# Splitting the low part of each unit of probabilities between GpSimd and VectorE

## The edit

Every unit's low part is cut by columns. GpSimd makes the first 5/8 (3/8 in the last two heads), rounded down to a multiple of 64, and VectorE the rest; TensorE waits for both before it multiplies the unit with the values.

```diff
-ON_POOL = [(u % 10 not in (2, 5, 8) if u < (H - AHEAD) * NU else u % 5 in (1, 3)) for u in range(UT)]
-POOL_BEFORE = [sum(ON_POOL[:u]) for u in range(UT + 1)]
...
+POOL_SHARE = 5 / 8
+POOL_SHARE_LATE = 3 / 8
+
+def low_split(u):
+    share = POOL_SHARE if u < (H - AHEAD) * NU else POOL_SHARE_LATE
+    w = sum(QC - q0 for _, q0 in UNITS[u % NU][1])
+    return int(w * share) // 64 * 64, w
...
-                        if ON_POOL[u]:
-                            w = width(UNITS[u % NU][1])
-                            pool.wait_ge(exp_done, b * UT + u + 3)
-                            pool.tensor_tensor(p_lo[:, u % 4, 0:w], p32[:, u % 4, 0:w], p_hi[:, u % 4, 0:w],
-                                               ALU.subtract).then_inc(lo_pool, 1)
+                        cut, _ = low_split(u)
+                        pool.wait_ge(exp_done, b * UT + u + 3)
+                        pool.tensor_tensor(p_lo[:, u % 4, 0:cut], p32[:, u % 4, 0:cut], p_hi[:, u % 4, 0:cut],
+                                           ALU.subtract).then_inc(lo_pool, 1)
...
-                        if not ON_POOL[u]:
-                            w = width(UNITS[k][1])
-                            dve.wait_ge(exp_done, b * UT + u + 3)
-                            dve.tensor_tensor(p_lo[:, u % 4, 0:w], p32[:, u % 4, 0:w], p_hi[:, u % 4, 0:w],
-                                              ALU.subtract).then_inc(lo_dve, 1)
+                        cut, w = low_split(u)
+                        dve.wait_ge(exp_done, b * UT + u + 3)
+                        dve.tensor_tensor(p_lo[:, u % 4, cut:w], p32[:, u % 4, cut:w], p_hi[:, u % 4, cut:w],
+                                          ALU.subtract).then_inc(lo_dve, 1)
...
-                    if ON_POOL[u]:
-                        pe.wait_ge(lo_pool, pool_units(b, u) + 1)
-                    else:
-                        pe.wait_ge(lo_dve, dve_units(b, u) + 1)
+                    pe.wait_ge(lo_pool, b * UT + u + 1)
+                    pe.wait_ge(lo_dve, b * UT + u + 1)
```

## The computation

```python
q = (x @ Wq + bq).reshape(b, t, H, D)      # rotated by cos/sin, as k is
attn = jnp.einsum('bikgd,bjkd->bkgij', qg, k) * D ** (-0.5)
attn = jnp.where(causal, attn, jnp.finfo(dt).min)
p = jax.nn.softmax(attn.astype(jnp.float32), axis=-1).astype(dt)
out = jnp.einsum('bkgij,bjkd->bikgd', p, v).reshape(b, t, H * D)
return out @ Wo
```

## The kernel as it stood

| | |
|---|---|
| time, median of 3 runs | 3085.52 us (3085.17 to 3087.96) |
| the profiled execution, time / span | 3087.76 us / 3086.0 us |
| granted clock of TensorE, mean | 0.894 of full speed |
| busy over the span: TensorE, VectorE, GpSimd, ScalarE | 83%, 61%, 43%, 38% |
| low parts on GpSimd (L624), 424 instructions | 776.6 us busy |
| low parts on VectorE (L1111), 216 instructions | 313.7 us busy |
| maxima on VectorE (L1089), 1120 instructions | 609.9 us busy |

### Profiler output for the unedited kernel

One profiled execution on the slowest core, in us unless ns is written; L12 is line 12 of the kernel. 1 busy time (PEld: TensorE's weight loads), 2 busy tenths in 40 slices (PEclk: granted clock), 3 DMA queues, 4 the chain that ended last, 5 costly groups with the idle time before them and its releaser, 6 DMA issues.

```text
span 3086.0 us, 58576 instructions
## 1 busy us (share of the span) xinstructions
PE 2569.6 (83%) x21024; PEld 1445.9 (47%) x21048; DVE 1877.5 (61%) x2799; ACT 1186.9 (38%) x1718; POOL 1339.9 (43%) x873
## 2 busy tenths in 40 slices
PE   6478888888718999998966888888871799999898
PEld 4444555555404555534433355555540355553344
DVE  3558999998693333323535799999968433332353
ACT  1132565565443333322212255656543433332221
POOL 0035888887650000004732488888765100000365
PEclk9589999999858999968987999999986799997799
DMA  4222000000201111113542210000011011111343
GB/s 180 100 69 89 18 12 12 7 2 2 93 17 52 51 51 51 68 55 100 151 126 87 70 32 12 18 7 2 2 63 48 35 52 52 67 51 62 91 128 120
DMA packets 106779, 177.84 MB, mean 58 GB/s; under 512 B 15365, under 2 KB 61446, under 8 KB 104230
## 3 DMA queue, kind: packets, MB, share of 16 engines
q1 hardware_dynamic: 106246, 170.38, 17.0%
q10 hardware_dynamic: 288, 4.19, 0.3%
HBM read 109.39 MB, written 65.01 MB: 57 GB/s over the span
## 4 chain that ended last, share of the span: by engine, by line
PE 49%; POOL 24%; issue 15%; DVE 7%; ACT 2%; DMA 2%; DVEq 1%; POOLq 0%; SPq 0%; ACTq 0%
POOL p_lo L624 19%; PE ps L1603 11%; PE ps L1626 11%; PE ps L1704 4%; PE ps L1707 4%; PE ps L1705 4%; PE ps L1684 2%; PE ps L1683 2%; PE ps L1616 2%; PE ps L1443 1%; PE ps L1583 1%; POOL xf L647 1%; PE ps L1643 1%; PE ps L1381 1%; PE ps L1452 1%
## 5 line engine op out<-in xcount | busy, mean ns | idle before, releaser
L624 POOL TENSOR_TENSOR p_lo<-p 128x1024 f16<-128x1024 f32 (+2 forms) x424 | 776.6, 1854 | 172.6 <-ACT p L776 171.3
L776 ACT ACTIVATE p<-ps 128x1024 f32<-128x1024 f32 (+2 forms) x640 | 569.6, 895 | 334.5 <-PE ps L1516 331.1
L1089 DVE TENSOR_REDUCE row_max<-ps 128x1 f32<-128x512 f32 (+2 forms) x1120 | 609.9, 599 | 75.2 <-PE ps L1455 44.7
L684 POOL TENSOR_TENSOR o_th<-o_th,mu_l 128x512 f32<-128x512 f32 x128 | 195.2, 1551 | 1028.6 <-DMA o_th<-logits_scratch 1028.4
L1452 PE MATMUL ps<-k_stack,q_stack 96*128 96x512 f16 (+3 forms) x1280 | 391.8, 358 | 88.7 <-DVE row_max L1089 67.9
L1516 PE MATMUL ps<-v_stack,p 128*128 128x65 f16 x4352 | 364.7, 197 | 48.5 <-POOL p_lo L624 47.3
L1494 PE MATMUL ps<-q_stack,k_stack 97*128 97x512 f16 (+3 forms) x1280 | 372.8, 362 | 35.9 <-ACT p L776 30.3
L1516 PEld LDWEIGHTS ps<-v_stack,p 128*128 128x128 bf16 x4352 | 315.8, 100 | 106.2 <-POOL p_lo L624 65.2
L1516 PE MATMUL ps<-v_stack,p_lo 128*128 128x65 f16 x4352 | 363.2, 196 | 0.0
L1111 DVE TENSOR_TENSOR p_lo<-p 128x1024 f16<-128x1024 f32 (+1 forms) x216 | 313.7, 1457 | 30.2 <-ACT p L776 30.2
L1626 PE MATMUL ps<-xln_h,o_tl 128*128 128x512 f16 x1024 | 320.2, 379 | 0.1
(11 more groups left out here) (226 smaller groups left out, 4154.6 us busy)
## 6 DMA issues: line engine op xcount, KB each, us to landing
logits_scratch<-l_st SPq DMA_DIRECT2D x64, 512.0 KB, 3.5
o_th<-logits_scratch SPq DMA_DIRECT2D x128, 256.0 KB, 3.2
q_stack<-qk_scratch SPq DMA_DIRECT2D x96, 128.0 KB, 2.9
qk_scratch<-o_tl SPq DMA_DIRECT2D x40, 256.0 KB, 2.2
x_scratch<-xf SPq DMA_DIRECT2D x32, 256.0 KB, 2.0
w_sb<-in_L_ffn_W_dram SPq DMA_DIRECT2D x32, 256.0 KB, 2.9
o_th<-in_L_ffn_W_dram SPq DMA_DIRECT2D x32, 256.0 KB
mu_h<-x_scratch SPq DMA_DIRECT2D x8, 1024.0 KB, 7.9
```

Of the source, the lines that this page charges most:

```text
L624: pool.tensor_tensor(p_lo[:, u % 4, 0:w], p32[:, u % 4, 0:w], p_hi[:, u % 4, 0:w], ALU.subtract).then_inc(lo_pool, 1)
L776: act.activation(p32[:, u % 4, 0:w], scores_of(u, w), ACT.Exp, scale=SM_SCALE).then_inc(exp_done, 1)
L1089: dve.reduce_max(row_max[:, (w // NA + AHEAD) % 2, i, p:p + 1], ps[:, RING_BANK["unit", w], 0:cols], AX.X).then_inc(a_max, 1)
```

## On the chip

Run time went up by 2.8%.

The change makes the kernel slower: 3173.14 us against 3085.35 us in the same comparison, a ratio of 1.0284 (95% interval 1.0266 to 1.0301), some 88 us.

What follows compares the result with a forecast made beforehand. VectorE, the fullest engine, was taken to bound the kernel: +56 to +200 us over 28 heads, less up to 56 of idle time, gives 0 to +145; +80 was taken, so 3165 us, 8 in 10 between 3080 and 3265.

Steps and rivals of the forecast that it cites:

- VectorE pays, through columns and the number of instructions: Low parts outside the last two heads: VectorE goes from six to twenty instructions a head, 30% to 40% of columns.
- The price of a piece with GpSimd at work: VectorE's low parts at contended means, 1611 ns for 1024 columns and 829 for 384: +7 us a head.
- The price of a piece alone: VectorE's low parts priced without GpSimd at work, 1.2 ns a column: +2 us a head.
- The two engines slow each other, and meet more often: VectorE and GpSimd start on the same exponentials, so meet more often; hence a little above the middle, +80 us.
- Idle time gives back up to 56 us: VectorE's 6.65% idle time, some 2 us a head, may take up to 56 us of the added work.
- The sum, set in the middle of 0 to +145: Over 28 heads +56 to +200 us, with idle time 0 to +145; taken a little above the middle, +80 us.
- The way to the other side: Low parts come earlier, TensorE waits less: 0.1 us a unit over 560 units, ending at 3030 us; faster 0.2.
- The last two heads, for which nothing was put down: In the last two heads VectorE has no maxima to make; no gain or loss was put down.

## Looking back

### Why the prediction was right

Main cause: VectorE, already busy for 93 us of 100 where attention also takes its maxima, was given more work than its idle time could hold, and TensorE waits for its maxima. In the first batch, outside the last two heads, its low parts went from 118.4 to 214.2 us, its idle time from 33.5 to 6.5 us, and the stretch grew by 45 us; in the second it grew by 47. Less 4.6 us won in the last two heads, that is the 88 us measured (85.3 between the two traces): 3085.35 to 3173.14 us, where 3165 was forecast in a range from 3080 to 3265. The forecast had who pays and why; that its size came within 8 us is partly luck: two of its steps missed, and a term of some 45 us that it left out brought the sum from its upper end to near the middle that it had taken.

- **VectorE pays, through columns and the number of instructions: right.** With its old columns in twenty pieces a head the kernel lost 1.00%, with the new columns in eight whole units 0.54%, with both 2.84%. The last is more than the sum, in part because VectorE's idle time can be taken from only once: 33.5 us a batch before, 7.3 with the pieces alone, 25.0 with the whole units alone, 6.5 with both.
- **The price of a piece with GpSimd at work: right, partly by luck.** 829 ns was taken for 384 columns, 824 came; +7 us a head was forecast, (214.2 - 118.4) / 14 = +6.8 came. But the 829 was the mean of a window that reached into the last two heads. Where maxima are taken, whole units of 384 columns had 766 ns, so such a piece became dearer with the change. By the forecast's own prices (1.22 ns a column, 0.36 us an instruction) the six low parts before make 8.7 us a head, not the 8.5 that it wrote; 118.4 / 14 = 8.5 came.
- **The price of a piece alone: too low, a step that missed.** It was taken as 1.2 ns a column with nothing fixed, +2 us a head. With GpSimd's pieces cut to 64 columns VectorE's took 552 ns for 384 columns and 337 for 192: about 1.12 ns a column and 0.12 us an instruction. At the alone prices (1.22 us for 1024 columns, 1.08 for 896, 0.55 for 384 and 0.34 for 192) a batch goes from 91 to 142 us, +3.6 us a head. For an addition of two 32-bit tensors the Trainium skill (VectorE: DVE Perf Modes, section on the TRN2 errata) has (N + 151) / 0.96 ns; an estimate by it for the subtraction here, of which one operand has 16 bits, is 557, 357 and 1224 ns for 384, 192 and 1024 columns. The traces agree to within 20 ns, with 552, 337 and 1220.
- **The two engines slow each other, and meet more often: right, and it is about half of what VectorE's low parts cost more.** Of the 95.8 us that they cost more in a batch, about 51 are their price alone and 45 standing still: from 27 to 72 us. One instruction stands still for less (0.32 us before, 0.26 after), but there are 279 in place of 84. With GpSimd's pieces taken down to 64 columns and the columns between left out, the kernel fell to 3032 us. A VectorE piece of 384 columns that begins while GpSimd's runs ends 0.42 us after it, whether it began 0.99 or 0.27 us ahead of that end (also the median of the 181 that began so in the first batch); alone it takes 0.54. The Trainium skill (SBUF — State Buffer, section "SBUF: two separate sides") has this as an exclusive lock on a shared pair of ports, taken by a VectorE operation with two SBUF inputs against a GpSimd operation that reads SBUF, and held for the whole instruction. The trace agrees, but for the 0.12 us of the second instruction that pass while it is held up.
- **Idle time gives back up to 56 us: right in size.** It gave back 27 us in the first batch, 53 in all. But it is not only a room that added work fills: with GpSimd's pieces down to 64 columns VectorE was busy no longer than before (427.6 us to 428.5), and its idle time was 8.4 us in place of 33.5.
- **The sum, set in the middle of 0 to +145: the size came out, the reason for it did not.** By the price with GpSimd at work and the idle time, both of which came, the sum would have been near the upper end: 28 x 6.8 - 53 = 137 us. The middle was taken as a compromise with the price alone, and that it was met is luck. The measured sum is lower than that as spans of neighbouring instructions overlap by about 0.08 us (a piece from 564.19 for 1.41 us ends at 565.60, and the next instruction began at 565.52): 95.8 us more of low-part spans made VectorE busy for only 72.0 us more (428.5 to 500.5). About 20 us of the difference are such overlaps, 3 us that VectorE's other instructions became shorter. The forecast took its prices from spans and its idle time from busy time, in which overlaps count once, and left this term out.
- **The way to the other side, low parts that come earlier by 0.1 us a unit: it did not happen, the other step that missed.** Outside the last two heads a unit's low part is whole 3.01 us after the end of its exponential on average, where it was 2.81. GpSimd's piece is shorter, but the unit waits for both, and VectorE's piece begins only 1.98 us after the exponential. Over 400 us TensorE's matrix engine waited for low parts for 14.9 us before and 0.3 after, and for maxima for 30.3 before and 71.7 after, so that it came to the low parts later. That later low parts cost nothing here shows in a kernel whose GpSimd pieces wait for VectorE's: they were whole 1.0 us later still, and the time was the same (ratios of 1.0285 and 1.0284).
- **The last two heads, for which nothing was put down:** they won 4.6 us, 2 to 3 us a batch. There are no maxima in them; a low part is whole later there too (3.0 us after the exponential, 2.4 before), and the cause stays open.

### What to carry to other kernels

Before work is cut between GpSimd and VectorE, ask which of the two still has idle time, and price the pieces by what the same instruction takes while the other engine is at work; a mean from such a stretch holds that already, but its spans overlap a little with their neighbours'. Subtractions that read both operands from SBUF, as here, do not run side by side on these engines: cut in two, a unit is whole only when the later engine has come to it, here 0.2 us later than before, and it pays the fixed part of an instruction and a wait once more. Setting them one after the other by a wait helps only where the second fits into the time until the first engine's next piece: with such a wait this kernel kept its 2.85% loss, and only behind its narrow units, where GpSimd's piece takes 0.51 us, did VectorE's next one never meet it.

### What the runs showed of the hardware

VectorE's and GpSimd's subtractions of SBUF operands exclude each other for the whole instruction but some 0.12 us, whichever came first. A VectorE piece of 384 columns takes 0.54 us alone, and one that begins while GpSimd is at work ends 0.42 us after it (the median of 181). GpSimd's 640 columns take 1.25 us alone, and one that began at the same moment as a VectorE piece of 0.54 us took 1.64. VectorE's maxima over PSUM do not take part: in the first batch after the change one of 512 columns takes a median of 678 ns both with GpSimd at work throughout (215 of them) and with it idle (46). What was not expected is that forbidding the pieces of one unit to meet changes nothing (3177.76 us, a mean of 848 ns against 824): GpSimd's piece, begun 0.14 us after VectorE's end and 1.25 us long, outlasts the time until VectorE's next, 0.99 us in the median.
